# Decoder layer with routed experts: first loads reordered, gate weights split a turn later, 79 expert tiles instead of 80

### What does this kernel compute?

```python
x = layernorm(x + attention(x))                 # 16 query heads, 4 key/value heads of 32, rope on half of each head
x = layernorm(x + mlstm(x, ctx, ctx))           # gates i and f from [q, k, v] @ Wi, Wf; 16 heads of 32, causal
flat = x.reshape(4096, 512)
logits = flat @ router_w.T                      # 16 experts, the best 2 of each token
for e in range(16):
    h = silu(flat @ Wu[e]) * (flat @ Wg[e])     # 512 -> 256
    out = out + combine[:, e:e+1] * (h @ Wd[e]) # 256 -> 512
out = out + silu(flat @ Su) * (flat @ Sg) @ Sd  # one shared expert, 512 -> 512
x = layernorm(flat + out)
```

### What was edited?

- The number of tiles is 79 (`TILES`); the tables keep their size of 80 (`MT`). Loops of four steps end one turn earlier, and the steps behind them are unrolled.
- SyncE issues `xT` of sequence 0 first, then `wqkv` in four parts with a semaphore each, both without waiting for GpSimd's clearing of `gb_sb`; then the small first loads; and the late ones (`wo`, router, shared expert) once the small ones have landed. GpSimd starts its loads of `x` and `ctxT`, and its fills of HBM, when the last part of `wqkv` has landed.
- TensorE's first products wait for `xT` and for their own part of `wqkv`; it waits for the other first loads before the first transposes.
- The high part of the gate weights (`gw_hi`, ScalarE) and the low part (`gw_lo`, VectorE) are made between turn 0 and turn 1, not ahead of turn 0.

```diff
--- before.py
+++ after.py
@@ -34,8 +34,8 @@
 N = B * S
 NT = N // P
 
-MT = (N * TOPK + E * (P - 1)) // P
-MT += -MT % 4
+TILES = (N * TOPK + E * (P - 1)) // P
+MT = TILES + -TILES % 4
 SPARE = E * N // P // P * P
 SCALE = 1.0 / math.sqrt(HD)
 LN_EPS = 1e-5
@@ -251,7 +251,8 @@
         ps = ctx.enter_context(nc.psum_tensor("ps", [P, 8, 512], F32))
 
 
-        first_in, late_in = sig("first_in", 12 * 16), sig("late_in", 7 * 16)
+        first_in, late_in = sig("first_in", 11 * 16), sig("late_in", 7 * 16)
+        wqkv_in = [sig(f"wqkv_in{c}", 16) for c in range(KC)]
         consts = sig("consts", 1)
         fills = sig("fills", 1)
         gsum = sig("gsum", 1)
@@ -327,8 +328,10 @@
         def qk2_bank(h):
             return 3 if h % 2 and not FIRST_S <= h < MAXIMA_AT else 0
 
-        def run(eng, body):
+        def run(eng, body, then=None):
             body(0, None, None, True)
+            if then is not None:
+                then()
             body(1, 0, None, True)
             with eng.Fori(2, B - 1) as i:
                 body(i, i - 1, i - 2, True)
@@ -354,17 +357,20 @@
 
         @block.sync
         def _(sp):
-            first = [(wqkv_sb[:, :, :], wqkv), (id_sb[:, :], ident), (cos_sb[:, :, :], rope_cos), (sin_sb[:, :, :, :], rope_sin),
+            first = [(id_sb[:, :], ident), (cos_sb[:, :, :], rope_cos), (sin_sb[:, :, :, :], rope_sin),
                      (mask_sb[:, :], mask), (gw_raw, gate_w), (iota_sb[:, :], iota), (before_sb[:, :], before),
                      (gb_sb[0:H, :], gate_b[0]), (gb_sb[H:GR, :], gate_b[0]),
                      (gb_sb[GR:GR + H, :], gate_b[1]), (gb_sb[GR + H:2 * GR, :], gate_b[1])]
             late = [(wo_sb[:, :, :], wo), (rw_sb[:, :, :], router_w), (rb_sb[:, :], router_b.partition_broadcast(P)),
                     (lns_sb[:, :], ln_scale.partition_broadcast(P)),
                     (su_sb[:, :, :], su), (sg_sb[:, :, :], sg), (sd_sb[:, :, :], sd)]
+            sp.dma_start(xT_sb[:, :, :], xT[0]).then_inc(xT_in.sem, 16)
+            for c in range(KC):
+                sp.dma_start(wqkv_sb[:, c, :], wqkv[:, c, :]).then_inc(wqkv_in[c].sem, 16)
             sp.wait_ge(consts.sem, 1)
-            sp.dma_start(xT_sb[:, :, :], xT[0]).then_inc(xT_in.sem, 16)
             for dst, src in first:
                 sp.dma_start(dst, src).then_inc(first_in.sem, 16)
+            sp.wait_ge(first_in.sem, 11 * 16)
             for dst, src in late:
                 sp.dma_start(dst, src).then_inc(late_in.sem, 16)
 
@@ -415,6 +421,7 @@
                 nc.gpsimd.iota(no_pairs[:, j, :, 0], [[1, P]], base=N + P * j, channel_multiplier=0).then_inc(fills.sem, 1)
             for r in range(GQ):
                 nc.gpsimd.memset(one_col[:, r, r:r + 1], 1.0).then_inc(pro.sem, 1)
+            pool.wait_ge(wqkv_in[KC - 1].sem, 16)
             pool.dma_start(x_sb[:, :, :], x_v[0]).then_inc(x_in.sem, 16)
             pool.dma_start(ctxT_sb[:, :, :], ctxT[0]).then_inc(ctxT_in.sem, 16)
             pool.wait_ge(fills.sem, 4 + E * N // P // P)
@@ -428,7 +435,7 @@
                            no_rows.unsqueeze(1).to_broadcast([P, SPARE // P, D])).then_inc(ids_clear.sem, 16)
             pool.wait_ge(pro.sem, 2 + GQ)
 
-            pool.wait_ge(first_in.sem, 12 * 16)
+            pool.wait_ge(first_in.sem, 11 * 16)
             for g in range(2):
                 for lo in (GR * g, GR * g + H):
                     nc.gpsimd.tensor_copy(gw_f[:, 0:KC, lo:lo + H], gw_raw[:, 0:KC, g, :]).then_inc(gsum.sem, 1)
@@ -524,11 +531,9 @@
 
         @block.scalar
         def _(act):
-            act.wait_ge(first_in.sem, 12 * 16)
+            act.wait_ge(first_in.sem, 11 * 16)
             nc.scalar.copy(idr_sb[:, :], id_sb[:, :]).then_inc(consts.sem, 1)
             nc.scalar.copy(maskr_sb[:, :], mask_sb[:, :]).then_inc(consts.sem, 1)
-            act.wait_ge(gsum.sem, 8)
-            nc.scalar.copy(gw_hi[:, :, :], gw_f[:, :, :]).then_inc(gwhi.sem, 1)
             act.wait_ge(pro.sem, 2 + GQ)
 
             def body(b, y, w, more):
@@ -658,29 +663,32 @@
                             take_hid(1)
                             square()
 
-            run(act, body)
+            def split_gates():
+                act.wait_ge(gsum.sem, 8)
+                nc.scalar.copy(gw_hi[:, :, :], gw_f[:, :, :]).then_inc(gwhi.sem, 1)
+
+            run(act, body, split_gates)
             wait(act, base_done, B - 1, ST)
             act.dma_start(one(base_v, B - 1), base[:, :, :]).then_inc(tables.base_last, 16)
 
         @block.vector
         def _(dve):
             rest = (dve.alloc_register("rest"), gwhi.sem)
-            dve.wait_ge(gwhi.sem, 1)
-            nc.vector.tensor_tensor(gw_lo[:, :, :], gw_f[:, :, :], gw_hi[:, :, :].bitcast(F32), ALU.subtract).then_inc(gwlo.sem, 1)
             nc.vector.memset(k_stack[96:98, :, :].bitcast(F32), -1.0).then_inc(gwlo.sem, 1)
             nc.vector.memset(gm_rows[:, :, :].bitcast(F32), 0.0).then_inc(gwlo.sem, 1)
+            dve.wait_ge(first_in.sem, 11 * 16)
             nc.vector.tensor_tensor(head_sel[:, :], id_sb[:, 0:H], id_sb[:, H:GR], ALU.add).then_inc(gwlo.sem, 1)
             nc.vector.tensor_reduce(is_lo[:, :], id_sb[0:GR, H:GR], AX.X, ALU.add).then_inc(gwlo.sem, 1)
             nc.vector.tensor_reduce(row_p[:, :], before_sb[:, :], AX.X, ALU.add).then_inc(gwlo.sem, 1)
             nc.vector.tensor_scalar(region[:, :], iota_sb[:, 0:E], float(N), None, ALU.mult).then_inc(gwlo.sem, 1)
             nc.vector.tensor_scalar(filled[:, :], iota_sb[:, 0:E], float(N), None, ALU.mult).then_inc(gwlo.sem, 1)
-            dve.wait_ge(gwlo.sem, 8)
+            dve.wait_ge(gwlo.sem, 7)
             nc.vector.tensor_scalar(row_p[:, :], row_p[:, :], -1.0, float(P - 1), ALU.mult, ALU.add).then_inc(gwlo.sem, 1)
             nc.vector.tensor_scalar(lo_sign[:, :], is_lo[:, :], 2.0, -1.0, ALU.mult, ALU.add).then_inc(gwlo.sem, 1)
-            dve.wait_ge(gwlo.sem, 10)
+            dve.wait_ge(gwlo.sem, 9)
             for t in range(ST):
                 nc.vector.tensor_scalar(token_f[:, t:t + 1], row_p[:, :], float(P * t), None, ALU.add).then_inc(gwlo.sem, 1)
-            dve.wait_ge(gwlo.sem, 12)
+            dve.wait_ge(gwlo.sem, 11)
             dve.wait_ge(pro.sem, 2 + GQ)
 
             def turn_of(b, y, w):
@@ -1059,6 +1067,8 @@
                     half()
 
             whole(0, None, None)
+            dve.wait_ge(gwhi.sem, 1)
+            nc.vector.tensor_tensor(gw_lo[:, :, :], gw_f[:, :, :], gw_hi[:, :, :].bitcast(F32), ALU.subtract).then_inc(gwlo.sem, 1)
             whole(1, 0, None)
             front(2, 1, 0)
             with dve.Fori(2, B - 2) as i:
@@ -1072,13 +1082,13 @@
         @block.tensor
         def _(pe):
             rest = (pe.alloc_register("rest"), consts.sem)
-            pe.wait_ge(first_in.sem, 12 * 16)
-            pe.wait_ge(consts.sem, 3)
 
             def body(b, y, w, more):
                 def qkv(t):
                     for lo, hi in ((0, 512), (512, QKV)):
                         for c in range(KC):
+                            if t == 0 and lo == 0 and y is None:
+                                pe.wait_ge(wqkv_in[c].sem, 16)
                             ins = nc.tensor.matmul(ps[:, 2 * t + lo // 512, 0:hi - lo], xT_sb[:, c, P * t:P * t + P],
                                                    wqkv_sb[:, c, lo:hi], start=c == 0, stop=c == KC - 1)
                     ins.then_inc(qkv_ready.sem, 1)
@@ -1088,7 +1098,7 @@
                     wait(pe, x1T_lo_done, y, 1)
                     wait(pe, ctx_lo_done, y, 1)
                     if w is None:
-                        pe.wait_ge(gwlo.sem, 10)
+                        pe.wait_ge(gwlo.sem, 12)
                     n = 0
                     for side, (hi, lo) in enumerate(((x1T_hi, x1T_lo), (ctxT_hi, ctxT_lo))):
                         for c in range(KC):
@@ -1167,6 +1177,9 @@
                 if w is not None:
                     ug(0)
                 if b is not None:
+                    if y is None:
+                        pe.wait_ge(first_in.sem, 11 * 16)
+                        pe.wait_ge(consts.sem, 3)
                     turn_qk()
                 if w is not None:
                     if b is None and y is None:
@@ -1419,15 +1432,15 @@
         def steps(eng, step, lags):
             for n in range(2 * W):
                 step(n, n)
-            with eng.Fori(2, MT // W) as r:
+            with eng.Fori(2, TILES // W) as r:
                 for j in range(W):
                     step(r * W + j, 2 * W + j)
-            for n in range(MT, MT + lags):
+            for n in range(TILES // W * W, TILES + lags):
                 step(n, n)
 
         def has(n, lag):
 
-            return not isinstance(n, int) or 0 <= n - lag < MT
+            return not isinstance(n, int) or 0 <= n - lag < TILES
 
         @block.sync
         def _(sp):
@@ -1483,15 +1496,15 @@
 
             wait(pool, tables.free_at, B - 1, PAIRS)
             pool.wait_ge(tables.ready, 1)
```

(18 more changed lines are left out.)

### What does the profiler show before the change?

One profiled execution on the slowest core, in us unless ns is written; L12 is line 12 of the kernel. 1 busy time (PEld: TensorE's weight loads), 2 busy tenths in 40 slices (PEclk: granted clock), 3 DMA queues, 4 the chain that ended last, 5 costly groups with the idle time before them and its releaser, 6 DMA issues. The chain is left out here.

```text
span 2051.4 us, 35492 instructions
## 1 busy us (share of the span) xinstructions
PE 1860.1 (91%) x11010; PEld 1192.4 (58%) x11011; DVE 1146.8 (56%) x2410; ACT 646.0 (31%) x1358; POOL 692.8 (34%) x754
## 2 busy tenths in 40 slices
PE   3879999999999999999999999998789999999990
PEld 2556575766657676665767667576455444444440
DVE  2467766676676667766766776775532222222225
ACT  0152333424233342433435243343302212221224
POOL 3124233242323324232242413233224444444440
PEclk8889999999999999999999999999889999999995
DMA  8254343443424334242443424234415676556449
GB/s 278 57 118 111 63 101 85 99 121 60 120 62 100 94 91 119 60 120 62 99 110 78 126 52 120 72 71 93 129 57 107 128 180 175 127 121 145 89 77 338
DMA packets 151788, 226.47 MB, mean 110 GB/s; under 512 B 32448, under 2 KB 107200, under 8 KB 149056
## 3 DMA queue, kind: packets, MB, share of 16 engines
q1 hardware_dynamic: 101616, 132.94, 24.8%
q0 software_dynamic: 38336, 92.38, 19.9%
q10 hardware_dynamic: 11792, 0.61, 0.4%
HBM read 94.70 MB, written 48.83 MB: 70 GB/s over the span
## 5 line engine op out<-in xcount | busy, mean ns | idle before, releaser
L1592 PE MATMUL ps<-ug_w,rowsT 128*128 x640 | 293.1, 601 | 7.9 <-SPq L1441 4.5
L481 POOL DMA_INDIRECT routed_ids<-pair_w,pos_w x64 | 64.0, 999 | 485.4 <-DVE pair_w L764 438.6
L1592 PEld LDWEIGHTS ps<-ug_w,rowsT 128*128 128x128 f32 x640 | 122.7, 193 | 164.1 <-issue 164.1
L1481 POOL DMA_INDIRECT sum_rows<-y_sb,pairs x80 | 127.3, 1591 | 248.6 <-DVE y_sb L1559 139.5
L1082 PE MATMUL ps<-wqkv_sb,xT_sb 128*128 128x256 f32 (+1 forms) x512 | 172.1, 490 | 15.9 <-ACT maskr_sb L529 15.9
L975 DVE SCALAR_TENSOR_TENSOR weighted<-ps,decay 128x384 f32<-128x384 f32 x256 | 140.4, 554 | 75.1 <-PE ps L1208 68.1
L886 DVE RECIPROCAL arden<-ps 128x256 f32<-128x256 f32 x64 | 112.5, 1758 | 114.5 <-PE ps L1336 104.9
L627 ACT ACTIVATE decay<-ps,g_col 128x256 f32<-128x256 f32 x256 | 121.6, 475 | 171.5 <-PE ps L1191 120.4
L1547 DVE SCALAR_TENSOR_TENSOR silu<-tanh,ps 128x256 f32<-128x256 f32 x80 | 33.7, 421 | 252.0 <-ACT tanh L1502 252.0
L868 DVE TENSOR_REDUCE smax<-ps 128x2 f32<-128x512 f32 x256 | 164.0, 682 | 15.6 <-PE ps L1265 15.6
L1265 PE MATMUL ps<-k_stack,q_stack 96*128 96x256 f32 x512 | 121.2, 349 | 43.7 <-DVE weighted L975 15.2
(11 more groups left out here) (253 smaller groups left out, 3673.4 us busy)
## 6 DMA issues: line engine op xcount, KB each, us to landing
q_stack<-qkT_hi SPq DMA_DIRECT2D x128, 128.0 KB, 3.9
mk_stack<-ctxT_hi SPq DMA_DIRECT2D x128, 128.0 KB
mq_stack<-qkT_hi SPq DMA_DIRECT2D x128, 128.0 KB, 2.4
ug_w<-in_expert_ug SPq DMA_DIRECT2D x16, 1024.0 KB, 5.8
xT_sb<-in_xT SPq DMA_DIRECT2D x16, 512.0 KB, 3.3
x_sb<-in_x POOLq DMA_DIRECT2D x16, 512.0 KB, 3.7
ctxT_sb<-in_ctxT POOLq DMA_DIRECT2D x16, 512.0 KB, 4.0
q_stack<-qkT_lo SPq DMA_DIRECT2D x64, 128.0 KB, 4.9
```

The source lines that it names most:

```text
L1481: pool.indirect_dma_start(out=sum_dram, out_offset=bass.IndirectOffsetOnAxis(ap=tables.pairs[:, m, 0:1], axis=0), in_=y_sb[:, m % W, :], i ...
L1592: ins = nc.tensor.matmul(ps[:, 2 + k % 2, :], rowsT[:, k % 2, c, :], ug_w[:, bass.ds(slot, 1), c, :].rearrange("p o n -> p (o n)"), start= ...
```

### How long did it take before?

| | |
|---|---|
| median of 3 runs | 2054.07 us |
| lowest, highest | 2053.21, 2058.03 us |
| profiled execution: its own time | 2052.97 us |
| profiled execution: span | 2051.4 us |
| mean granted TensorE clock | 0.952 of full speed |
| busy, PE (TensorE matmul) | 1860.1 us, 91% |
| busy, DVE (VectorE) | 1146.8 us, 56% |
| busy, POOL (GpSimd) | 692.8 us, 34% |
| busy, ACT (ScalarE) | 646.0 us, 31% |
| TensorE busy, 0 to 50 us | 16.45 us |
| TensorE busy, 1560 to 1900 us (experts) | 335.53 us of 340 |

### What happened to the run time?

About level: a run takes 0.33% less time than it did.

The changed kernel took 2047.69 us (median of 13 runs, 2041.36 to 2051.36) where the kernel before took 2053.63 us (13 runs, 2048.22 to 2059.00). The ratio is 0.9967, with a 95% interval of 0.9955 to 0.9980: 6.8 us faster, between 4.1 and 9.2 us.

What follows compares the result with a forecast made beforehand. It took nearly always busy DMA engines to bound the stretch before the first scores, and back-to-back expert tiles on TensorE the end. Sum: 2054.1 - 5.5 (start) - 5.8 (tile) + 0.5 (gate weights) = 2043.3 us, range 2037.0 to 2047.5 us.

Steps and rivals of the forecast that it cites:

- the start: Before the first score product: products end about 11 us earlier, part reaches the scores; gain 5.5 us, first score near 41 us.
- the tile: End of the experts: tiles run back to back every 5.81 us, so one tile less takes 5.8 us off.
- the gate weights: Low part moves into VectorE's stream between sequences 0 and 1, an operation of 0.85 us; charged 0.5 us.
- the right limit: Before the first score product: DMA engines almost never idle, about 0.9 busy from 2.5 to 32.5 and 36 to 46 us.
- The gap at 33 us: DMA engines before the first score product: some 2.5 us between two busy stretches, which can go.
- one load need not come first: Before the first score product: the ctx load can go from this stretch; no time of its own.
- The way to the other side: Late weights and q_stack copies queue badly, first scores about 10 us later, tile's gain eaten: about 2058 us; slower 0.02.
- The opposite case: Stack copies pass the late loads freely before the first scores, the whole 11 us arrive: 2037.8 us; no separate chance.

### Why the prediction held in its direction and missed at the start

The forecast was 10.8 us of gain: 5.5 us from the start, 5.8 us from the tile, less 0.5 us for the gate weights. Measured were 6.8 us (4.1 to 9.2). On the 2054.1 us from which the forecast started, the measured ratio gives 2047.3 us, just inside the range of 2037.0 to 2047.5 us. That is luck: one of the two gains did not come, and the time stayed in the range only because its upper edge lies 4.2 us above the forecast and the tile measured somewhat more than its 5.8 us.

**Main cause.** The whole gain is the expert tile that is no longer run. With the 79 tiles alone, on the old start, the kernel took 2047.53 us against 2054.62 us, ratio 0.9963 (0.9950 to 0.9976). With the new start alone it took 2054.26 us, ratio 1.0005 (0.9997 to 1.0014): nothing. That run also has the gate weights made later, so it says that the start and this move together give nothing.

**The tile, forecast 5.8 us: right.** TensorE works through the tiles back to back, one every 5.81 us, and what follows hangs on the last of them. From the first to the last of the up and gate products it took 470.3 us with 80 tiles and 464.1 us with 79, 6.2 us less. The last add started 7.2 us earlier in the changed kernel's trace (1994.02 us, before 2001.23); 1.4 us of that was there already at the first of these products (1520.6, before 1522.0). The 7.6 us measured with 79 tiles alone (4.9 to 10.3) leave room for the 5.8 us.

**The start, forecast 5.5 us: this is the step that failed; it gave 0.** The prediction named the right limit, and still took a gain from it. It held that the products of sequence 0 would end about 11 us earlier, and that the DMA engines, almost never idle before the first score product, would let half of that through: a gap in their work at 33 us would close, loading would begin about 1 us earlier, one load need not come first, and some copies would overlap with loads. None of these had a time of its own. Measured, link by link:

- The products ended 9.3 us earlier (18.91 us, before 28.24). They started at 5.67 us, where some 5 us were forecast, but took 13.24 us and not 12.34, as TensorE's weight loads waited up to 1.34 us for the second part of `wqkv`.
- The copies into `q_stack` were first issued 8.5 us earlier (24.59 us, before 33.05). They stand behind transposes that took 1.94 us, 1.06 us before: TensorE's granted clock was 0.50 of full speed from 21.3 to 23.3 us, its lower level of 1.2 GHz, after the engine had worked from 5.67 to 18.91 us and rested until 21.30; before, it was 1.00 from 30.5 to 32.0 us, after a rest of the same 2.4 us. The new start is not what lowered it: with the new start alone the same transposes took 1.06 us, and on the old start with 79 tiles 1.70 us.
- The copies of the high part then landed 16.1 us after their issue, not 3.3 us. The last of the late weights, which SyncE had issued ahead of them on the same queue, took 22.2 us from its issue at 14.67 us, so it landed at 36.9 us. The load of the next sequence's `xT`, issued at 18.94 us on this queue, landed at 39.3 us, and the first copy at 40.1 us. Before, the last late weight landed at 32.1 us (11.60 + 20.5), ahead of the first copy's issue. The copies of the same moment into `k_stack`, on GpSimd's queue, took 8.5 us, 3.5 us before.
- The first score product waits for the copies of the low part. SyncE got through the issue of the eight high ones in 9.40 us, before in 5.53 us, so the low ones were issued from 34.04 us, only 4.6 us earlier than before (38.63), and they landed 11.3 us after their issue, not 4.7 us (medians). 6.6 us longer and 4.6 us earlier are the 2.0 us by which the first score product came later: 48.62 us, before 46.62.
- The gap at 33 us did close. But a new one opened: from 9.5 to 11.5 us the DMA engines were busy for 0.11 of the time, as SyncE held the late loads back until the small first loads had landed, and GpSimd its loads until the last part of `wqkv` had.
- Nothing else of what was counted on came. Loading did not begin earlier (95 GB/s from 1.25 to 2.5 us before, 98 after), and no load was kept out of the stretch: 14.28 MB went by in the first 50 us in both kernels. They kept the DMA engines busy for 88.8% of it, before 83.6%, so the overlap of copies and loads brought no saving in their time.
- How much of the 2 us belongs to the change is open: with the old start and 79 tiles the first score product came at 49.08 us, with the new start and 80 tiles at 47.57 us, so the two starts cannot be told apart by it.

That the late loads ahead of the copies are what ate the earlier products was shown by moving the seven late loads behind the copies of turn 0, all else as in the changed kernel. The copies landed 3.5 us after their issue, and the first score product came at 38.12 us, 10.5 us earlier. That run took 2042.69 us, ratio 0.9949 (0.9935 to 0.9964), because the output product of turn 0 then waited 8.35 us for late loads under one shared semaphore, where it waited 2.93 us for VectorE in the changed kernel. With `wo` ahead of the copies on a semaphore of its own, and the other six behind, the first score product came at 39.90 us, the output product at 75.36 us without such a wait (83.84 us in the changed kernel), and the kernel took 2041.02 us, ratio to before 0.9925 (0.9912 to 0.9939). That is 8.6 us below the changed kernel by the ratios, 6.7 us by the medians. So the start had some 8 us to give, and earlier products pay only when the copies behind them go ahead of loads that are not needed yet. Both runs keep the early products; the new order on the old start was not run, but there the copies were issued only at 33.05 us and landed 3.3 us later, so it had little to win.

Neither run tells the queue and the engines apart: the late loads left SyncE's queue and the shared DMA engines at the same time. Sending them at the same moment by another queue would have shown it, and was not run.

The Trainium skill, page "DMA: Bandwidth & Descriptors", section "Queues, rings and completion order", says that on each DMA engine the descriptors of one ring are taken in their order, while the engine goes round robin between the rings that have work. The trace agrees as far as it goes: 16.1 us for copies behind the late loads on their own queue, the first of them landing after these loads; 8.5 us for copies of the same moment on the other queue; 3.5 us in both queues with the late loads moved away. The copies on the other queue are smaller, 32 KB beside 128, and have fills of HBM ahead of them, so the difference of 16.1 and 8.5 us is not one of the queue alone.

**The gate weights, forecast 0.5 us of cost: none seen.** From the first score product of turn 0 to the first mLSTM product of turn 1 there were 67.25 us before (46.62 to 113.87) and 67.14 us after (48.62 to 115.76). The operation, 0.66 us at 93.03 us, stands where VectorE had waited 1.19 us for GpSimd before.

**The way to the other side.** It was put as a queue in which the first scores come about 10 us later. The copies of the high part did take 12.8 us longer to land, but they had been issued 8.5 us earlier, and by the last copy, of the low part, the loss was 2.0 us. The opposite case, in which the stack copies pass the late loads and the whole start arrives, was given 2037.8 us; it did not occur in this change, and the two reordered kernels show what it takes.

### What carries over to other kernels?

When a stretch is bound by the DMA engines, as the first 46 us are here, do not expect a gain from starting its compute earlier unless the transfers that the compute waits for also move ahead of those it does not need; count what stands in front of them on their own queue. Give a load that is needed early a semaphore of its own, since a count shared with later loads makes the first user wait for the last of them (8.35 us here, where 2.93 us were due without them). An early wait that is there to keep an order can open a hole in a saturated resource (0.11 busy over 2 us here, 0.67 without the wait), so look at the busy share before and after it.

### What did the runs show of the hardware?

The same bytes cost the DMA engines different time: the 14.28 MB of the first 50 us took 83.6% of 16 engines (53.2 + 30.4) before and 88.8% (60.1 + 28.7) after, 2.6 us more of each engine. The changed kernel moves `wqkv` in four parts, so that there are 6416 packets and not 5984, and its copies overlap with more of the loads. The number of packets is not the reason: without SyncE's wait for the small first loads there were 6416 packets and 14.28 MB as well, and the share was 84.7% (55.9 + 28.8). The overlap remains, and is not shown to be the cause.

The same copies of 128 KB into `q_stack` landed 16.1 us after their issue with all late loads ahead of them, 6.4 us with only the 1 MB of `wo` sent before them, and 3.5 us with none. In the second case `wo` had landed at 20.5 us, before the first copy was issued (23.20 us), but GpSimd's last fill of HBM landed only at 27.0 us, and the copies on GpSimd's queue took 6.2 us as well, so these 3 us point to the shared engines rather than to a place in one queue.

Between single profiles the turns of the first stage drift against each other. The last load of `xT` was issued at 1254.9 us before, 1253.6 us in the changed kernel, 1257.6 us with the tiles alone and 1251.8 us with the start alone, though the first score products lay at 46.6, 48.6, 49.1 and 47.6 us. A difference of 2 to 3 us read from a pair of traces of this kernel, fifteen turns away from its cause, is not evidence; the runs of each part were. One source of the drift can be read: the 16 output products of turn 0 took 7.13 us at a granted clock of 1.00 in the changed kernel, and 10.14 us at 0.70 with 79 tiles alone and 10.19 us at 0.70 without SyncE's wait, each behind the same 2.93 us of rest.
